# Two long steps a turn instead of three short ones in a two-layer graph attention kernel

## What was changed

A step holds three pairs of heads and a turn two steps: step 0 has pairs 0 to 2 of layer 0 of graph n, step 1 has both pairs of layer 1 of graph n-2 and pair 3 of layer 0 of graph n. Six PSUM banks hold heads; two of them (4 and 5) also take the attended, in two parts, and three (0 to 2) also take jobs, so that only two banks are jobs' own. Values of layer 0 are kept in two copies and the residual of layer 1 in three. Layer 1 runs two turns behind, and the loop runs from turn -2 to G+3 instead of -1 to G+1. All lists of engine work are reordered. The low halves of the later weights are made by GpSimd, and weights of the pairs come in two transfers instead of four. In the diff the lines taken away from the four engines' lists, from `attend` and from `score` are left out; the listing above has them.

```diff
-    STEPS = 3
-    HEADS = 4
-    FIRST_TURN, LAST_TURN = -1, G + 1
+    STEPS = 2
+    PAIRS = 3
+    HEADS = 2 * PAIRS
+    FIRST_TURN, LAST_TURN = -2, G + 3
 
     def exists(g):
         return 0 <= g < G
@@ -41,33 +42,58 @@
     def clamp(g):
         return min(max(g, 0), G)
 
-    def step_exists(S):
+    def pair_exists(S, q):
         n, u = divmod(S, STEPS)
-        return exists(n) if u < 2 else exists(n - 1)
-
-    def steps_before(S):
-        n, u = divmod(S, STEPS)
-        return 2 * clamp(n) + clamp(n - 1) + (u if exists(n) else 0)
+        return exists(n - 2) if u and q < 2 else exists(n)
+
+    ALL_PAIRS = [(S, q) for S in range(STEPS * FIRST_TURN, STEPS * LAST_TURN + STEPS) for q in range(PAIRS)
+                 if pair_exists(S, q)]
...
     JOBS = {
-        ("qk0", 2): (1, 0), ("out0", 0): (2, -1), ("qk0", 3): (0, 0),
-        ("turn1", 0): (1, -1), ("v0", 0): (2, 0), ("v0", 1): (0, 0), ("qk1", 0): (1, -1), ("qk1", 1): (2, -1),
-        ("turn0", 0): (0, 1), ("v1", 0): (1, -1), ("out1", 0): (2, -2), ("qk0", 0): (0, 1), ("qk0", 1): (2, 1),
+        ("out1", 0): (0, 0, -4), ("v0", 0): (0, 1, 0), ("v0", 1): (0, 0, 0),
+        ("qk0", 3): (0, 1, 0), ("turn0", 0): (0, 0, 1), ("qk1", 0): (0, 2, -2), ("qk1", 1): (0, 3, -2),
+        ("qk0", 0): (0, 4, 1),
+        ("v1", 0): (1, 1, -2), ("out0", 0): (1, 0, -1),
+        ("qk0", 1): (1, 1, 1), ("qk0", 2): (1, 0, 1), ("turn1", 0): (1, 2, -1),
     }
-    BANKS = 3
+    OWN = 2
+    BANKS = OWN + 3
     SPLIT = ("qk0", "qk1", "turn0", "turn1")
...
-        residual1 = sb("residual1", [P, T, D])
+        residual1 = sb("residual1", [P, 3, T, D])
...
-        values0 = sb("values0", [P, T, INNER0])
+        values0 = sb("values0", [P, 2, T, INNER0])
...
         head_bank = [bank(f"head{h}") for h in range(HEADS)]
-        attended = bank("attended")
-        jobs = [bank(f"jobs{b}") for b in range(BANKS)]
+        attended = head_bank[4:6]
+        jobs = [bank(f"jobs{b}") for b in range(OWN)] + head_bank[:BANKS - OWN]
...
@@ GpSimd
             for n in range(FIRST_TURN, LAST_TURN + 1):
                 S = STEPS * n
                 normalize(S, 0)
                 normalize(S, 1)
...
                 normalize(S, 2)
+                add_bias0(n - 1)
                 normalize(S, 3)
+                normalize(S, 4)
+                normalize(S, 5)
+                add_bias1(n - 2)
+                if n == FIRST_TURN + 1:
+                    weights_low(W0_V)
+                    weights_low(WO0_ALL)
+                if n == 1:
+                    weights_low(WO1_ALL)
+                scale0(n + 2)
                 S = STEPS * n + 1
...
                 normalize(S, 0)
                 normalize(S, 1)
...
                 normalize(S, 2)
+                scale1(n - 1)
                 normalize(S, 3)
...
+                normalize(S, 4)
+                normalize(S, 5)
+                if n == 0:
+                    weights_low(W1_ALL)
...
@@ ScalarE
             for n in range(FIRST_TURN, LAST_TURN + 1):
                 S = STEPS * n
...
+                if n == FIRST_TURN + 1:
+                    for p in W0_QK:
+                        weights_high(p)
+                attended_high(S - 2, 0)
+                attended_high(S - 2, 1)
                 exps(S, 0)
...
                 exps(S, 1)
                 exps(S, 2)
                 exps(S, 3)
+                job(n, ("v0", 0))
+                exps(S, 4)
+                job(n, ("v0", 1))
+                exps(S, 5)
                 for h in range(HEADS):
                     copy_turned(S - 1, h)
                 job(n, ("qk0", 3))
+                job(n, ("turn0", 0))
+                if n == FIRST_TURN + 1:
+                    weights_high(W0_V)
+                job(n, ("qk1", 0))
+                job(n, ("qk1", 1))
+                job(n, ("qk0", 0))
+                if n == FIRST_TURN + 1:
+                    weights_high(WO0_ALL)
                 S = STEPS * n + 1
...
+                if n == 1:
+                    weights_high(WO1_ALL)
+                attended_high(S - 2, 0)
+                attended_high(S - 2, 1)
                 exps(S, 0)
...
                 exps(S, 1)
...
+                exps(S, 2)
+                job(n, ("v1", 0))
+                exps(S, 3)
+                exps(S, 4)
+                exps(S, 5)
                 for h in range(HEADS):
                     copy_turned(S - 1, h)
...
+                job(n, ("qk0", 1))
+                job(n, ("qk0", 2))
+                job(n, ("turn1", 0))
                 if n == 0:
                     weights_high(W1_ALL)
...
...
@@ VectorE
             for n in range(FIRST_TURN, LAST_TURN + 1):
                 S = STEPS * n
...
+                attended_low(S - 2, 0)
+                attended_low(S - 2, 1)
                 take_scores(S, (0, 1, 2, 3))
+                job(n, ("out1", 0))
+                take_scores(S, (4, 5))
+                make_mask1(n - 2)
+                for h in range(HEADS):
+                    invert(S, h)
+                if n == FIRST_TURN + 1:
+                    weights_low(0)
+                job(n, ("qk0", 3))
+                job(n, ("turn0", 0))
+                h0_low(n)
+                if n == FIRST_TURN + 1:
+                    weights_low(1)
+                    weights_low(2)
+                job(n, ("qk1", 0))
+                job(n, ("qk1", 1))
+                job(n, ("qk0", 0))
+                if n != FIRST_TURN + 1:
+                    norm0_x(n + 2)
+                    norm0_relu(n + 2)
+                S = STEPS * n + 1
+                attended_low(S - 2, 0)
+                attended_low(S - 2, 1)
+                take_scores(S, (0, 1, 2, 3, 4, 5))
+                if n != FIRST_TURN + 1:
+                    norm0_apply(n + 2)
                 invert(S, 0)
...
                 invert(S, 1)
+                invert(S, 2)
                 job(n, ("out0", 0))
                 norm1_moments(n)
...
                 invert(S, 3)
+                invert(S, 4)
+                invert(S, 5)
                 norm1_apply(n - 1)
...
+                make_mask0(n + 1)
+                job(n, ("qk0", 1))
+                job(n, ("qk0", 2))
+                if n == FIRST_TURN + 1:
+                    weights_low(3)
+                    norm0_x(n + 2)
+                    norm0_relu(n + 2)
+                    norm0_apply(n + 2)
                 job(n, ("turn1", 0))
...
...
@@ TensorE
             def attend(S):
...
+
                 n, u = divmod(S, STEPS)
...
+                for part, pairs in enumerate(((0, 1), (2,))):
+                    if not pair_exists(S, pairs[0]):
+                        continue
+                    if u and part == 0:
+                        pe.wait_ge(job_drained[bank_of(("v1", 0))], drained(n, ("v1", 0)))
+                    else:
+
+                        pe.wait_ge(job_drained[bank_of(("v0", 0))], drained(n, ("v0", 0)))
+                        pe.wait_ge(job_drained[bank_of(("v0", 1))], drained(n, ("v0", 1)))
+
+                    wait_if(pe, probsT_written, heads_to(S, HEADS - 1))
+                    if not pair_exists(S, 2) and pair_exists(S + 1, 2):
+                        pe.wait_ge(scores_taken, heads_to(S + 1, HEADS - 1))
+                    wait_if(pe, attn_low, parts_to(S - 1, 1))
+                    for q in pairs:
+                        for t in range(T):
+                            for e in range(2):
+                                if u and q < 2:
+                                    c = PAIR * q + HEAD * e
+                                    v = values1[:, t, c:c + HEAD]
+                                else:
+                                    c = PAIR * (3 if u else q) + HEAD * e
+                                    v = values0[:, n % 2, t, c:c + HEAD]
+                                last = pe.matmul(attended[part][HEAD * e:HEAD * (e + 1), q % 2 * N:(q % 2 + 1) * N],
+                                                 v, probsT[:, 2 * q + e, t, :], start=(t == 0), stop=(t == T - 1))
+                    last.then_inc(attended_done, 1)
+
+            def wait_job_banks(S, heads):
+                for h in heads:
+                    if OWN + h < BANKS:
+                        wait_if(pe, job_drained[OWN + h], bank_jobs_before_step(S, OWN + h))
 
             def score(S):
...
                 n, u = divmod(S, STEPS)
...
+                for q in range(PAIRS):
+                    if not pair_exists(S, q):
+                        continue
+                    if u and q < 2:
+                        pe.wait_ge(job_drained[bank_of(("qk1", q))], drained(n, ("qk1", q)))
+                        hi, lo = qk1_hi[:, q, :], qk1_lo[:, q, :]
+                    else:
+                        p = 3 if u else q
                         made = n if u else n - 1
...
+                        pe.wait_ge(job_drained[bank_of(("qk0", p))], drained(made, ("qk0", p)))
                         hi, lo = qk0_hi[:, p, :], qk0_lo[:, p, :]
...
+
```

(96 more changed lines are left out.)

293 lines of the change are left out of this document (94 added, 199 removed).

## The computation

```python
def _L0_gnn_ref(x, graph_mask, gamma, beta, w_qkv, w_out, b_out):      # 8 heads
    h = (x - mu) * jax.lax.rsqrt(var + LN_EPS) * gamma + beta
    q, k, v = jnp.split(h @ w_qkv.T, 3, axis=-1)
    scores = jnp.einsum('bihd,bjhd->bhij', q, k) * SCALE
    scores = jnp.where(mask[:, None], scores, MIN_SCORE)               # adj | eye
    probs = jax.nn.softmax(scores, axis=-1)
    out = jnp.einsum('bhij,bjhd->bihd', probs, v)
    return out @ w_out.T + b_out

# _L1_gnn_ref: the same with 4 heads, Wq, Wk, Wv, Wo, bo, and no norm inside
h = jnp.maximum(_layernorm(x, axis=-1), 0.0)
x = x + _L0_gnn_ref(h, adj, ...)
h = jnp.maximum(_layernorm(x, axis=-1), 0.0)
x = x + _L1_gnn_ref(h, adj, ...)
```

## The kernel as it stood

| | |
|---|---|
| median of 3 runs | 1143.6 us |
| profiled execution | 1142.93 us, span 1141.2 us, mean granted clock 0.994 |
| TensorE matmuls (PE) | 1107.4 us busy, 97% |
| VectorE (DVE) | 896.2 us, 79% |
| ScalarE (ACT) | 819.1 us, 72% |
| GpSimd (POOL) | 567.2 us, 50% |
| chain that ended last | PE 95%, DVE 2%, ACT 2% |
| window 400 to 800 us | PE 400.0 us busy with 3602 of its 9856 matmuls |
| window 0 to 30 us, window 1100 to 1141.2 us | PE 14.5 us and 29.4 us busy |
| L589 DVE qk_lo, L526 DVE attn_lo, L405 ACT attn_hi | 684, 692, 600 ns each |

### Profiler output for the unedited kernel

The page is one execution under the profiler, slowest core; times in us unless marked ns, Lnnn a source line. Parts: engine busy times, 40 slices in busy tenths (PEclk is TensorE's granted clock), DMA queues, the critical chain, the costliest instruction groups (busy, mean ns, idle before and its releaser), DMA issues.

```text
span 1141.2 us, 28606 instructions
## 1 busy us (share of the span) xinstructions
PE 1107.4 (97%) x9856; PEld 978.5 (86%) x9856; DVE 896.2 (79%) x3432; ACT 819.1 (72%) x2377; POOL 567.2 (50%) x650
## 2 busy tenths in 40 slices
PE   4989999999999999999999999999999999999996
PEld 4779898989898989898989898989898989898974
DVE  5778787888787888787888787888787788887753
ACT  4667776777776867677867677867677867677863
POOL 2354545454545454545454555454555455555442
PEclk9899999999999999999999999999999999999999
DMA  5000111110111110111110111110011110011000
GB/s 164 22 24 4 33 32 34 34 34 4 34 31 34 34 34 7 31 32 34 34 34 10 27 32 34 34 34 13 25 31 34 34 34 13 24 32 34 22 13 20
DMA packets 47886, 34.87 MB, mean 31 GB/s; under 512 B 19584, under 2 KB 46976, under 8 KB 47744
## 3 DMA queue, kind: packets, MB, share of 16 engines
q1 hardware_dynamic: 47168, 32.52, 10.0%
q10 hardware_dynamic: 576, 0.53, 0.2%
HBM read 24.64 MB, written 8.39 MB: 29 GB/s over the span
## 4 chain that ended last, share of the span: by engine, by line
PE 95%; DVE 2%; ACT 2%; DMA 0%; issue 0%; POOL 0%; SPq 0%; POOLq 0%; DVEq 0%
PE jobs L777 48%; PE attended L727 16%; PE head L769 14%; PE head L752 13%; PE jobs L849 3%; ACT probs L389 1%; DMA weights<-in_w 0%; DVE probs L506 0%; DVE weights_lo L484 0%; ACT probsT L398 0%; ACT attn_hi L405 0%; DVE attn_lo L526 0%; POOL probs L301 0%; DVE h L563 0%; DVE qk_lo L589 0%
## 5 line engine op out<-in xcount | busy, mean ns | idle before, releaser
L301 POOL TENSOR_TENSOR probs<-probs,inverse 128x512 f32<-128x512 f32 x384 | 412.0, 1087 | 504.5 <-DVE inverse L520 504.4
L389 ACT ACTIVATE probs<-probs,shift 128x256 f32<-128x256 f32 x768 | 381.0, 500 | 119.8 <-DVE shift L500 119.8
L506 DVE CUSTOM_DVE_ANT_0 probs<-head,mask 128x256 f32<-128x256 f32 x768 | 291.5, 418 | 0.2 <-issue 0.2
L398 ACT ACTIVATE probsT<-head 128x512 f32<-128x512 f32 x384 | 195.6, 592 | 6.6 <-PE head L769 6.4
L727 PE MATMUL attended<-probsT,values 128*64 128x256 f32 x1536 | 188.3, 388 | 0.7 <-ACT probsT L398 0.7
L769 PE MATMUL head<-identity,probs 128*128 128x128 f32 x1536 | 185.5, 274 | 3.5 <-POOL probs L301 3.0
L769 PEld LDWEIGHTS head<-identity,probs 128*128 128x128 f32 x1536 | 172.5, 141 | 9.1 <-POOL probs L301 3.9
L777 PE MATMUL jobs<-h0T_hi,weights_hi 128*128 128x256 f32 x512 | 153.1, 299 | 2.7 <-DVE h0T_lo L626 2.6
L727 PEld LDWEIGHTS attended<-probsT,values 128*64 128x64 f32 x1536 | 102.2, 137 | 55.8 <-issue 2.0
L389 ACT ACTIVATION_READ_ACCUMULATOR probs<-probs,shift 128x1 f32 x768 | 146.9, 191 | 0.0
L777 PE MATMUL jobs<-h0T_lo,weights_hi 128*128 128x256 f32 x512 | 144.6, 282 | 0.0
(11 more groups left out here) (73 smaller groups left out, 2495.1 us busy)
## 6 DMA issues: line engine op xcount, KB each, us to landing
x_in<-in_x SPq DMA_DIRECT2D x32, 256.0 KB, 3.1
x_again<-in_x SPq DMA_DIRECT2D x32, 256.0 KB, 3.5
out_x<-y SPq DMA_DIRECT2D x32, 256.0 KB, 2.2
adj<-in_adj SPq DMA_DIRECT2D x64, 64.0 KB, 2.5
weights<-in_w SPq DMA_DIRECT2D x16, 64.0 KB, 3.0
weights<-in_w SPq DMA_DIRECT2D x1, 768.0 KB, 6.7
bias_rows<-in_bias ACTq DMA_DIRECT2D x2, 256.0 KB, 4.8
weights<-in_w SPq DMA_DIRECT2D x1, 512.0 KB, 4.6
```

The lines of the kernel that those rows point to most:

```text
L301: pool.tensor_tensor(head, head, inverse[:, S % 2, h, :].unsqueeze(2).to_broadcast([P, T, N]), ALU.mult).then_inc(probs_written, 1)
L389: last = act.activation(head, head, ACT.Exp, bias=shift[:, S % 2, h, t:t + 1], scale=SCALE, accum_out=sums[:, S % 2, h, t:t + 1])
L398: act.activation(probsT[:, h, :, :], head_bank[h][:, :].rearrange("p (t n) -> p t n", t=T), ACT.Copy).then_inc(probsT_written, 1)
L506: last = dve.tensor_tensor_reduce(out=probs[:, k, h, t, :], in0=head_bank[h][:, t * N:(t + 1) * N], in1=mask[:, t, :], scale=1.0, scalar=L ...
```

## Expected

TensorE was taken to bound the old kernel, a ring through all engines the new: 1143.6 - 13 + 30 turns x 4.3 us gives 1260 us, plus 5 us of drain makes 1265 us, range 1165 to 1310 us.

## Timing with the edit

The edit cost 13.1% of the run time.

The changed kernel took 1292.93 us (median of 4 runs, 1292.48 to 1294.55) against 1144.06 us before (4 runs): a ratio of 1.1305, 95% interval 1.1288 to 1.1322. It is 149 us slower.

The account below looks back on a forecast made before the run.

Parts of the forecast that it names:

- fewer changes from one kind of product to another: On TensorE, 13 changes of kind of product a turn instead of 17, worth 0.4 us a turn, 13 us in 32 turns.
- The last product of step 0 waits 2.2 us a turn: TensorE wants VectorE's low half of h0T at 17.0 us into the turn, gets it at 19.2 us: 2.2 us lost.
- The third pair's scores wait 1.0 us: VectorE makes another graph's moments (2.7 us) ahead of the attended low halves, which these scores need: 1.0 us lost.
- The transposes of h1 wait 2.1 us: In step 1, scores, inverse, three normalizations, scale and norm come before TensorE may turn h1: 2.1 us lost.
- a ring of about 39 us: The losses follow one another round all engines, about 39 us long, against 33.8 us of TensorE work.
- waits that stood by themselves: Rival theory for the first pair's qk0 moved alone: each TensorE wait counts separately, about 1180 us; no chance given.
- A loss of 4.3 us a turn instead of 5.3 us: Over 30 full turns, 4.3 us each is lost, some of the 5.3 us being hidden where the norm runs uncontended.
- The longer drain: At the end of the run, layer 1's longer drain adds some 5 us, from 1260 to 1265 us.
- The three waits: TensorE's losses a turn for h0T's low half, the attended low half and the norm: 2.2, 1.0 and 2.1 us.
- The prediction's way to the other side: Lists slip until waits fall inside TensorE's 33.8 us, leaving the 13 us saved: 1131 us; chance of faster 0.17.

## Looking back

### Why the kernel became slower, and where the prediction was right and wrong

The cause of the slowdown is the order of work in the lists of VectorE, ScalarE and GpSimd. The change turned a kernel that had no idle time on TensorE (turns of 34.1 us, TensorE busy in all of it) into one in which a ring takes 38.6 us a turn: a closed way through the lists of all four engines, on which each piece waits for the one ahead of it. Three pieces stood in that ring only by their place: the product of the first pair's qk0 with its wait for h0T_lo, the moments of the next input ahead of the attended low halves, and a third normalization ahead of layer 1's scale. With those three moved, and steps, pairs and PSUM banks as the change has them, the kernel took 1184.5 us instead of 1292.9 us; with the moments moved once more, ahead of the inverses of step 0, it took 1176.0 us. So 117 of 149 us are order. These moves also changed which pieces of VectorE run beside GpSimd's, and they raised TensorE's clock; both are in the 117 us. Of the other 32 us, some 20 are a wait of 1.1 us a turn for VectorE's low half of a layer-1 projection (qk_lo) that was left, less the 0.4 us gained on TensorE; the rest is start and drain.

The shared banks have a part that stays open. The third pair's scores are written where the attended lies, and so wait for VectorE's low half of it. In the changed kernel the chain goes round without this wait, but with the first pair's qk0 moved alone it passed over it (58 us of waits). A kernel with the new steps and a bank for the attended alone was not run.

Point by point:

- TensorE bounds the kernel before, and fewer changes from one kind of product to another are worth 0.4 us a turn: this fits. With the waits mostly gone TensorE was busy 33.7 us of a turn against 34.1 us; no run changed the number of such changes alone. In the changed kernel as it stands this is under the ring and brings nothing.
- The last product of step 0 waits 2.2 us a turn for VectorE's low half of h0T: right in place and size, the size partly by luck. The wait was 2.15 us in the turns looked at, 63.0 us in 29 of them (2.2 us each). But the low half took 1133 ns, not the 684 ns of the kernel before, as GpSimd's bias addition ran beside it, and the prediction had no term for these 0.45 us.
- The third pair's scores wait 1.0 us for the attended low half: the place was right, the size was not. It was 12.1 us in 28.8 turns, 0.4 us a turn. At full clock it was 0.8 us (22.2 us in 28 times in the kernel whose clock stayed at 1.00); in some turns attend and the product ahead of it ran partly at half the clock, and TensorE came so late that the wait was small or gone. This is the wait for the shared bank.
- The transposes of h1 wait 2.1 us for the norm: the size was wrong, it was 0.6 us (17.3 us in 28 times). The pieces cost what was predicted: three normalizations 3.04 us in all, the scale 0.70 us, the norm 2.17 us. The clock is not the reason either: with the clock at 1.00 the wait was the same 0.6 us (16.8 us in 27 times). Why TensorE came to it that much later than predicted, or the norm earlier, stays open.
- The losses follow one another in a ring of about 39 us: right, 38.6 us. Taking pieces out of it showed it. With the first pair's qk0 moved to the end of step 1 the wait for h0T_lo (73 us in the whole run) was gone, but the kernel fell by 33 us only, as the wait for the attended low half grew from 15 to 58 us and a new one of 23 us came up; waits that stood by themselves would have given 1180 us, and it took 1259.7 us. With layer 1's scale moved ahead of one normalization of 1.05 us the kernel fell by 31 us, though the wait it feeds was 25 us in all; with the moments moved alone it fell by 28 us, while the wait for the attended low half fell by 14 us and the one for h0T_lo rose by 17 us. In these last two TensorE's busy time fell too, by 18 and 28 us, with a higher clock, so they alone would not show a ring.
- A loss of 4.3 us a turn instead of 5.3 us, "as some of the 5.3 us should be hidden where the norm runs uncontended": this step failed. The norm took 1120 ns a half as before, and the loss against TensorE's own work was 38.6 - 33.7 = 4.9 us a turn.
- The longer drain adds 5 us: this term was mis-sized. What lies outside mid-run took 181 us against 161 us, some 20 us more for about as many matmuls. Counted as the prediction does, with 30 turns at the mid-run loss of 4.4 us (133 us of the 149), start and drain are left with 16 us. So the 28 us by which 1265 us was too low are shared by this term (11 to 15 us) and the loss a turn (12 to 17 us).
- The prediction had no term for TensorE's clock. The granted clock was 1.00 in mid-run before, and 0.97 after. With 18 transposes put into the wait for h0T_lo, so that the clock stayed up, the kernel took 1274.7 us: the clock is some 18 us of the slowdown. That the ring's length came out near the prediction is partly luck. The three waits were 3.2 us a turn (92.4 us in 28.8 turns) and not 5.3 us, while TensorE's own work was 35.3 us a turn and not 33.8 us. About 1.0 us of that excess is the clock: with the clock at 1.00 TensorE was busy 34.3 us a turn besides the transposes (1043.5 less 61.6 us in 28.6 turns).

The prediction's way to the other side, in which the lists slip against each other until the waits fall inside TensorE's own time and the kernel takes 1131 us, did not come about: a slip shortens no piece, and every piece of a ring waits for the one ahead of it.

### What to carry to other kernels

When a stage is made longer and fewer, write down for each engine what stands ahead of the piece that another engine waits for, and follow the longest way round through the lists: if it is longer than the fullest engine's work, that is the new turn, however low the shares of busy time are. The list of waits tells where the ring touches TensorE, not what each piece is worth; a wait that is taken away comes back at the next place, and three small moves together gave more (108 us) than one by one (92 us). Look at what will run beside a piece in its new place, and at what a shared bank makes it wait for. Start and drain are counted in full: with three more turns in the loop they cost some 10 to 20 us here, by how one counts.

### What the runs showed of the hardware

The same wait does not always cost the same clock. In the changed kernel the wait for h0T_lo was 2.15 us in two turns running; behind the one that ended at 605.34 us the granted clock was 0.50 (1.2 GHz) for a while and twelve products took 2.64 us, behind the one that ended at 644.32 us it was 1.00 (2.4 GHz) and they took 1.69 us. Ahead of both TensorE had been busy without a wait for over 17 us. Stretches of the first (columns as above):

```profile
604.00:606.00 2.00, 0.66 (x4) 0.67 (x5) 1.86 (x3) 1.08 (x3) 0.73 (x1) 0.94 0.00 0
606.00:608.00 2.00, 2.00 (x12) 1.78 (x12) 0.48 (x1) 0.00 (x1) 0.00 (x0) 0.50 0.00 0
608.00:610.00 2.00, 2.00 (x14) 1.22 (x16) 1.35 (x3) 0.59 (x1) 0.00 (x0) 0.71 0.00 0
610.00:612.00 2.00, 2.00 (x26) 1.32 (x22) 1.88 (x9) 0.99 (x2) 0.39 (x2) 1.00 0.02 1
```

The Trainium skill, TensorE: Matmul & The Clock Gate, section "HAM oscillation — how this bites in real kernels", tells of waits that bring the clock down so that each next piece of matmul work starts at the lower rate. The trace agrees for the first of the two turns, not for the second. The products that start late here are on the ring, so every engine's turn grows by what they lose at half the clock; with transposes in the wait the kernel took 18 us less.

VectorE's instructions became up to three times as long when they met one of GpSimd's. Groups by line, VectorE, 100 to 1080 us, in the kernel with the three moves, where relu_x falls among GpSimd's bias addition and normalizations and h0T_lo does not:

```profile
L590 DVE TENSOR_SCALAR relu_x<-x_in,moments 128x256 f32<-128x256 f32 x54 | 55.7, 1071 | 1.0
L668 DVE TENSOR_TENSOR h0T_lo<-h0T,h0T_hi 128x512 fp32r<-128x512 f32 x29 | 20.6, 710 | 20.2 <-ACT h0T_hi L458 20.2
```

and in the kernel with the moments ahead of the inverses, where it is the other way round:

```profile
L668 DVE TENSOR_TENSOR h0T_lo<-h0T,h0T_hi 128x512 fp32r<-128x512 f32 x28 | 43.3, 1545 | 19.5 <-ACT h0T_hi L458 19.5
...
L590 DVE TENSOR_SCALAR relu_x<-x_in,moments 128x256 f32<-128x256 f32 x54 | 16.7, 351 | 1.0
```

The same instruction on the same shapes takes 351 or 1071 ns, and 710 or 1545 ns, by what GpSimd does beside it; in the changed kernel as it stands, beside the bias addition, h0T_lo takes 1133 ns. The Trainium skill, SBUF — State Buffer, section "Who interferes with whom", says that a VectorE instruction with two inputs in SBUF contends with a GpSimd instruction that reads SBUF, and that `tensor_scalar` can take the pair of ports which the two engines share. The traces agree for both kinds. A piece that is moved in a list therefore has to be priced with what runs beside it in its new place. For the three moves together the forecast was 1150 us and the time 1184.5 us, and with the moments ahead of the inverses 1150 to 1164 us and 1176.0 us; neither forecast had a term for the piece that met GpSimd in its new place.
